# A recommendation tower: two more features looked up by matmul, and a new order of look-ups, layers and pair loads

**Profile.** The page is one execution under the profiler, slowest core; times in us unless marked ns, Lnnn a source line. Parts: engine busy times, 40 slices in busy tenths (PEclk is TensorE's granted clock), DMA queues, the critical chain, the costliest instruction groups (busy, mean ns, idle before and its releaser), DMA issues.

```text
span 535.6 us, 6733 instructions
## 1 busy us (share of the span) xinstructions
PE 436.2 (81%) x2320; PEld 352.3 (66%) x2320; DVE 296.5 (55%) x718; ACT 215.7 (40%) x480; POOL 314.2 (59%) x248
## 2 busy tenths in 40 slices
PE   0998779498788199898989359998998999989627
PEld 0876678477677187777678156776677675687526
DVE  3999759467586176576496235839297331322200
ACT  2335345425244242635342154546334443453202
POOL 6889806678586727586767606758773756460000
PEclk9999889988989779998999759999998999989958
DMA  8787684555558713592386621457273312430310
GB/s 216 180 236 214 165 202 112 143 142 131 122 142 184 179 39 83 126 222 77 89 196 165 158 48 54 136 130 194 62 187 75 96 49 54 103 79 1 80 27 1
DMA packets 40324, 65.60 MB, mean 122 GB/s; under 512 B 20489, under 2 KB 23177, under 8 KB 40292
## 3 DMA queue, kind: packets, MB, share of 16 engines
q1 hardware_dynamic: 32612, 49.45, 36.1%
q0 software_dynamic: 7680, 15.74, 12.4%
HBM read 56.63 MB, written 8.53 MB: 122 GB/s over the span
## 4 chain that ended last, share of the span: by engine, by line
PE 48%; DVE 18%; DMA 10%; SPq 8%; POOL 7%; ACT 5%; issue 5%; DVEq 0%; ACTq 0%
PE short_bank L523 17%; DVE one_hot L685 12%; PE long_bank L413 11%; PE long_bank L436 11%; POOL rows L376 7%; DMA whole_table<-in_tbl 6%; SPq L333 5%; DVE low_table L662 4%; PE short_bank L483 4%; PE long_bank L452 4%; ACT combined L569 2%; DMA scratch<-dots 2%; DMA rows<-in_tbl,all_ids 1%; SPq L319 1%; PE long_bank L467 1%
## 5 line engine op out<-in xcount | busy, mean ns | idle before, releaser
L376 POOL DMA_INDIRECT rows<-in_tbl,all_ids x240 | 313.4, 1306 | 164.7 <-issue 68.6
L685 DVE TENSOR_SCALAR one_hot<-spread_ids,chunk_row 128x512 fp32r<-128x512 int32 x368 | 151.6, 484 | 66.8 <-PE long_bank L413 65.2
L523 PE MATMUL short_bank<-combined 128*128 128x108 f32 x1024 | 136.9, 300 | 45.7 <-ACT combined L575 14.6
L413 PE MATMUL long_bank<-one_hot,high_table 125*128 125x512 f32 x368 | 149.3, 406 | 23.2 <-DVE one_hot L685 19.5
L523 PEld LDWEIGHTS short_bank<-combined 128*128 128x128 f32 x1024 | 134.4, 215 | 50.1 <-issue 33.0
L413 PE MATMUL long_bank<-one_hot,low_table 125*128 125x512 f32 x368 | 146.8, 399 | 0.0
L713 DVE COPY dots<-short_bank 32x108 f32<-32x108 f32 x256 | 69.6, 272 | 88.6 <-PE short_bank L523 75.2
L413 PEld LDWEIGHTS long_bank<-one_hot,high_table 125*128 125x128 f32 x368 | 71.3, 194 | 42.7 <-issue 24.7
L585 ACT COPY dots<-short_bank 32x108 f32<-32x108 f32 x256 | 61.4, 240 | 53.4 <-PE short_bank L523 49.4
L413 PEld LDWEIGHTS long_bank<-one_hot,low_table 125*128 125x128 f32 x368 | 71.3, 194 | 14.5
L547 ACT CAST high_table<-whole_table 125x1024 fp32r<-125x1024 f32 (+1 forms) x44 | 48.2, 1096 | 59.5 <-DMA whole_table<-in_tbl 59.3
(11 more groups left out here) (20 smaller groups left out, 111.3 us busy)
## 6 DMA issues: line engine op xcount, KB each, us to landing
whole_table<-in_tbl SPq DMA_DIRECT2D x36, 448.0 KB
spread_ids<-in_ids_by_feature SPq DMA_DIRECT2D x44, 256.0 KB, 4.6
scratch<-dots SPq DMA_DIRECT2D x32, 208.0 KB, 3.0
whole_table<-in_tbl SPq DMA_DIRECT2D x8, 560.0 KB
rows<-in_tbl,all_ids POOLq DMA_INDIRECT x240, 3.6
pairs<-scratch SPq DMA_DIRECT2D x96, 29.2 KB
whole_table<-in_tbl SPq DMA_DIRECT2D x36, 52.0 KB
scratch<-dots SPq DMA_DIRECT2D x32, 52.0 KB, 3.2
```

The source lines that it names most:

```text
L376: nc.gpsimd.indirect_dma_start(rows[:, t % 2, slot, :], None, tables[f][:, :], bass.IndirectOffsetOnAxis(ap=all_ids[:, t, slot - 1:slot], ...
L413: last = nc.tensor.matmul(long_use(job), table_parts[part][0:ROWS_K, s % TABLE_PLACES, c, :], one_hot[0:ROWS_K, (chunks_before(s) + c) % H ...
L523: last = nc.tensor.matmul(short_use(t, N_GROUPS + b)[:, q * SQUARE:(q + 1) * SQUARE], combined[:, t % 2, samples, :].rearrange("d j v -> d ...
L685: last = nc.vector.tensor_scalar(to, of, row, None, ALU.is_equal)
```

**Starting point.**

| stretch, us | what it holds | length | PE busy | DVE busy | granted clock | DMA share |
|---|---|---|---|---|---|---|
| 0 to 70 | look-ups of block 0 | 70 | 49.77 | 55.80 | 0.98 | 0.74 |
| 70 to 186 | tiles of block 0 | 116 | 87.21 | 73.94 | 0.90 | 0.61 |
| 186 to 314 | tiles of block 1 | 128 | 106.30 | 73.86 | 0.90 | 0.53 |
| 314 to 427 | tiles of block 2 | 113 | 105.63 | 70.62 | 0.96 | 0.43 |
| 427 to 499 | tiles of block 3 | 72 | 67.67 | 21.72 | 0.98 | 0.22 |
| 499 to 536 | stores, pair loads and layers of the last half block | 37 | 19.62 | 0.55 | 0.75 | 0.19 |

**Computes.**

```python
# B = 2048 samples, 26 features, vectors of 128; 1000 to 125000 rows a table
e = jnp.stack([tbl_0[ids[:, 0]], ..., tbl_25[ids[:, 25]]], axis=1)     # (B, 26, 128)
combined = jnp.concatenate([dense[:, None, :], e], axis=1)             # (B, 27, 128)
inter = jnp.einsum('bfd,bgd->bfg', combined, combined)[:, iu0, iu1]    # 351 pairs
h = jnp.concatenate([dense, inter, dense], axis=1)                     # (B, 607)
h = jnp.maximum(h @ W_top1 + b_top1, 0.0)                              # 512
h = jnp.maximum(h @ W_top2 + b_top2, 0.0)                              # 256
y = h @ W_top3                                                         # (B, 1)
```

**Modification.**

- Features 4 and 8 move from the gathers to the look-ups: 13 looked up with 112 chunks a block, 13 gathered. There are 20 places for one-hot matrices instead of 15, and the high part is made two look-ups ahead instead of three.
- Behind a block's first tile stand layers 1 and 2 of the block before and no look-ups; behind tiles 1 to 3 stand 4, 4 and 5 look-ups of the next block (layer 3 and the last piece of layer 2 behind tile 1).
- Looked-up vectors have one place of 512 columns, instead of a first half and a doubled second half; tile 0 of every block is moved into `combined` in three pieces.
- Dots are stored and loaded by whole blocks, except in the last block, by halves. The store comes after tile 3; two look-ups' loads go ahead of the wait for it, and the 12 pair loads go three at a time among the table loads. For the last half block ScalarE's queue issues half of the stores and pair loads.
- The transposes of the next tile come in one piece, after one step of the jobs. Gathers for tile t + 2 always wait for the dots of tile t.

```diff
-LOOKED_UP = {0: 1250, 2: 1250, 1: 1000, 5: 1000, 7: 1000, 9: 1000, 17: 1000, 20: 1000, 22: 1000, 24: 1000, 25: 1000}
+LOOKED_UP = {0: 1250, 1: 1000, 5: 1000, 7: 1000, 2: 1250, 4: 1250, 8: 1250, 9: 1000, 17: 1000, 20: 1000, 22: 1000, 24: 1000,
+             25: 1000}
-HOT_PLACES = 15
+HOT_PLACES = 20
-SPLIT_AHEAD = 3
+SPLIT_AHEAD = 2
-LOOKS_AFTER = [range(0, 2), range(2, 5), range(5, 8), range(8, N_LOOK)]
+LOOKS_AFTER = [range(0), range(0, 4), range(4, 8), range(8, N_LOOK)]
+FIRST_MOVES = [(0, 8), (8, 11), (11, N_LOOK)]
+STEPS_BEFORE_TURN = 1
-LEAD = [12, 12, 12, 5]
+LEAD = [HOT_PLACES, 10, 10, 10]
 def jobs_after(t):
-    if m == 0:
-        return look(1, LOOKS_AFTER[u])
...
-    third = outs(m - 2, THIRD) if m > 1 else []
-    return [third + outs(m - 1, [0, 1]) + look(m + 1, LOOKS_AFTER[0]),
-            outs(m - 1, [2]) + look(m + 1, LOOKS_AFTER[1]),
-            outs(m - 1, [3, 4]) + look(m + 1, LOOKS_AFTER[2]),
-            look(m + 1, LOOKS_AFTER[3]) + outs(m - 1, [5])][u]
+    looks = look(m + 1, LOOKS_AFTER[u])
+    if m == 0 or u > 1:
+        return looks
+    return outs(m - 1, range(5)) if u == 0 else outs(m - 1, [5]) + looks[:1] + outs(m - 1, THIRD) + looks[1:]
...
-        first_looked_up = sb("first_looked_up", [P, N_LOOK, HALF_COLS])
-        last_looked_up = sb("last_looked_up", [P, 2, N_LOOK, HALF_COLS])
+        looked_up = sb("looked_up", [P, N_LOOK, COLS])
...
         @block.sync
-                if u == PER_HALF and m < LAST:
-                    load_pairs(m, 0)
-                if u % PER_HALF == PER_HALF - 1:
-                    store_dots(m, u // PER_HALF)
-                    if m == LAST:
-                        load_pairs(m, u // PER_HALF)
                 looks = [of_block * N_LOOK + n for kind, of_block, n in JOBS[t] if kind == "look"]
-                for s in looks[:1]:
-                    load_ahead(s)
-                if u == PER_BLOCK - 1 and m < LAST:
-                    load_pairs(m, 1)
-                for s in looks[1:]:
-                    load_ahead(s)
+                v, last = unit_of(t)
+                if t + 1 < UNIT_ENDS[v]:
+                    for s in looks:
+                        load_ahead(s)
+                    continue
+                wait_for_dots(v)
+                if v < LAST:
+                    store(v, range(IN_QUAD))
+                    for s in looks[:2]:
+                        load_ahead(s)
+                    wait_for_scratch(v)
+                    per_look = -(-len(PAIR_LOADS) // len(looks[1:]))
+                    for i, s in enumerate(looks[1:]):
+                        if i > 0:
+                            load_ahead(s)
+                        load(v, PAIR_LOADS[i * per_look:(i + 1) * per_look])
+                elif v == LAST:
+                    store(v, range(IN_QUAD))
+                    wait_for_scratch(v)
+                    load(v, PAIR_LOADS)
+                else:
+                    store(v, range(IN_QUAD // 2))
+                    wait_for_scratch(v)
+                    load(v, PAIR_LOADS[0::2])
...
         @block.gpsimd
-                if layer_steps(t):
-                    pool.wait_ge(dots_done, (t + 1) * FILLS)
-                else:
-                    pool.wait_ge(turned_done, (t + 2) * N_GROUPS)
+                pool.wait_ge(dots_done, (t + 1) * FILLS)
                 gather(t + 2)
...
             def long_work(t):
+                steps = long_steps(JOBS[t])
+                if t + 1 < TILES:
+                    for _ in range(STEPS_BEFORE_TURN):
+                        next(steps, None)
+                    turn_tile(t + 1)
+                for _ in steps:
                     pass
```

More of the change, by code:

```diff
@@ L62 @@
 PAIR_SLICES = K_TILES - 1
-PAIR_LOADS = PAIR_SLICES * IN_QUAD
+PAIR_LOADS = [(k, j) for k in range(PAIR_SLICES) for j in range(IN_QUAD)]
 STORES = 2 * IN_QUAD
@@ L143, in moves_by, with unit_of, unit_tiles @@
 def moves_by(t):
-    return t + 1 + sum(t >= twice for twice in MOVED_TWICE)
+    return t + 1 + (len(FIRST_MOVES) - 1) * (t // PER_BLOCK + 1)
+def unit_of(t):
+    v = next(i for i, end in enumerate(UNIT_ENDS) if t < end)
+    return v, t - UNITS[v][0] * PER_BLOCK - UNITS[v][1] // P
+def unit_tiles(v):
+    return (UNITS[v][2] - UNITS[v][1]) // P
 def pair_rows():
@@ L231, in build @@
         dots_by_dve = sem("dots_by_dve")
-        scratch_stored = [sem(f"scratch_stored{h}") for h in range(2)]
-        pairs_loaded = [sem(f"pairs_loaded{h}") for h in range(2)]
+        scratch_stored = [sem(f"scratch_stored{i}") for i in range(3)]
+        pairs_loaded = [sem(f"pairs_loaded{i}") for i in range(3)]
         y_stored = sem("y_stored")
@@ L256, in group_views, with unit_dots, unit_scratch @@
                     short_use(t, g)[:, 0:n * P].rearrange("d (s p) -> d p s", s=n))
+        def unit_dots(v):
+            m, a, b = UNITS[v]
+            return dots[:, VECTORS * a // IN_QUAD:VECTORS * b // IN_QUAD].rearrange("p (v q) -> p v q", v=VECTORS)
+        def unit_scratch(v):
+            return block_scratch if v < LAST else half_scratch[v - LAST]
         def dots_views(t, b, j):
-            h, u = divmod(t % PER_BLOCK, PER_HALF)
+            v, u = unit_of(t)
             at = u * QUADS + b * PER_BANK
@@ L262, in dots_views, with stored, loaded, store_dots @@
                 "p (q c) -> p c q", q=PER_BANK)
-            return dots[j * BAND:(j + 1) * BAND, h, :, at:at + PER_BANK], of[:, j * VECTORS:(j + 1) * VECTORS, :]
-        def pairs_rows(h, k, j):
+            return unit_dots(v)[j * BAND:(j + 1) * BAND, :, at:at + PER_BANK], of[:, j * VECTORS:(j + 1) * VECTORS, :]
+        def stored(v):
+            return scratch_stored[max(0, v - LAST + 1)], STORES * 16 * (v + 1 if v < LAST else 1)
+        def loaded(v):
+            return pairs_loaded[max(0, v - LAST + 1)], len(PAIR_LOADS) * 16 * (v + 1 if v < LAST else 1)
+        def store_dots(v, j):
+            a, r = j * BAND, VECTORS - WRAP_SPRAY
+            of, to = unit_dots(v), unit_scratch(v)
+            return [(to[:, j, 1:VECTORS, :], of[a:a + BAND, 1:VECTORS, :]),
+                    (to[r:VECTORS, j, VECTORS:WRAPPED, :], of[a + r:a + VECTORS, 0:REACH, :])]
+        def load_pairs(v, k, j):
             step = IN_QUAD * WRAPPED + 1
             at = step * F_PER_K * k + j * WRAPPED + 1
-            own = scratch[h].rearrange("f j g q -> (f j g) q")[at:at + step * F_PER_K]
-            return own.rearrange("(f k) q -> f k q", k=step)[:, 0:REACH]
+            of = unit_scratch(v).rearrange("f j g q -> (f j g) q")[at:at + step * F_PER_K]
+            of = of.rearrange("(f k) q -> f k q", k=step)[:, 0:REACH]
+            quads = unit_tiles(v) * QUADS
+            to = UNITS[v][1] + j * quads
+            return pairs[0:K_PAIRS, k, to:to + quads], of
         @block.sync
@@ L308, in load_weights, with wait_for_dots, store, wait_for_scratch @@
                     sp.dma_start(bias2[:], b2.rearrange("(k p) -> p k", p=P)).then_inc(weights_loaded, 16)
[L310 to L327, removed]
-                    sp.wait_ge(job_done, NUMBER["out", m - 1, LAYER1 - 1] + 1)
[L330 to L334, removed]
+            def wait_for_dots(v):
+                sp.wait_ge(dots_by_act, UNIT_ENDS[v] * FILLS)
+                sp.wait_ge(dots_by_dve, UNIT_ENDS[v] * FILLS)
+                if 0 < v < LAST:
+                    sp.wait_ge(*loaded(v - 1))
+            def store(v, js):
+                for j in js:
+                    for to, of in store_dots(v, j):
+                        sp.dma_start(to, of).then_inc(stored(v)[0], 16)
+            def wait_for_scratch(v):
+                sp.wait_ge(*stored(v))
+                if 0 < v <= LAST + 1:
+                    m = UNITS[v][0]
+                    sp.wait_ge(job_done, NUMBER["out", m - 1, LAYER1 - 1] + 1)
+            def load(v, which):
+                for k, j in which:
+                    to, of = load_pairs(v, k, j)
+                    sp.dma_start(to, of).then_inc(loaded(v)[0], 16)
             sp.dma_start(all_ids[:], ids_by_tile).then_inc(ids_loaded, 16)
@@ L416, in look_up @@
                                                     stop=(c == CHUNKS[n] - 1 and part == LOW))
-                    if h == 0:
-                        last.then_inc(half_used, 1)
-                last.then_inc(job_done, 1)
+                        if c == part_chunks[-1]:
+                            last.then_inc(half_used if h == 0 else job_done, 1)
+                        yield
             def layer1(v, o):
@@ L431, in layer1 @@
                     if o == 0 and k == 1:
-                        for h in range(a // HALF_COLS, b // HALF_COLS):
-                            pe.wait_ge(pairs_loaded[h], (m + 1) * PAIR_LOADS * 16)
+                        pe.wait_ge(*loaded(v))
                     rows_k = P if k == 0 else K_PAIRS
@@ L483, in turn_tile, with long_steps @@
                         last = nc.tensor.transpose(short_use(t, g)[:, q * P:(q + 1) * P], rows[:, t % 2, slot, :], identity[:])
```

(116 more changed lines are left out.)

29 lines of the change are left out of this document (12 added, 17 removed).

**Estimate beforehand.** It took TensorE's work plus waits at block ends to bound the look-up blocks, and VectorE the start. Start +11, blocks -13, -11, +3, -1 and tail -5 summed to -16 us, giving 524 us, range 503 to 548.

**Outcome.** The kernel now needs 4.6% more time.

The changed kernel is slower: 565.98 us (median of 10 runs) against 542.19 us for the kernel before on the same chip, a ratio of 1.0458 with a 95% interval of 1.0421 to 1.0495. Ratios in this text are taken from fast runs alone, so they are not exactly the quotients of the medians. The profiled execution spans 558.4 us, against 535.6.

What follows compares the result with a forecast made beforehand.

Steps and rivals of the forecast that it cites:

- The features' price: Four blocks: 20 more chunks each at 0.46 us add 36.5 us on TensorE; 32 fewer transposes give back about 4.
- the sum by blocks: Start about +11 us, first block -13, second -11, third +3, fourth -1, tail -5: together -16 us.
- the floor of TensorE's work: Blocks with look-ups: TensorE's own work, 88 us in the first (look-ups 51, dots about 30, transposes 7), 110 in the second.
- The start: Before the first block's dots: bound by VectorE, 20 more one-hots and two splits, about +11 us.
- The tail: Kernel's end: last pair load started 14 us after the stores; two queues sharing stores and loads give -5 us.
- The waits that the order was to remove: Block ends: stores and 12 pair loads precede the next table load, delaying look-up, copy and move; two waits, 14.6 and 13.6 us.
- The way named to the other side: VectorE too slow, nine look-up tiles each wait some 3 us, clock sinks, about 550 us; no separate chance given.

**Why the prediction was wrong.**

The forecast was 524 us, 3% faster; the kernel took 565.98 us, 4.6% slower. **The main cause is the two added looked-up features: with the new order and the old 11 features the kernel took 522.07 us, a ratio of 0.9726 to the kernel before, and with all 13 the ratio is 1.0458. The features cost 7.3 points (a point is 1% of the time before), some 39 us, and the new order's gain of 2.7 points, some 15 us, is too small to pay for them.**

- **The features' price was nearly right, for a partly different reason.** The forecast put 36.5 us of added matmuls less 4 us of saved transposes on TensorE, about 33 us, against some 39 measured. By the traces of the new order with 11 and with 13 features TensorE is busy 28 us longer (436.2 to 464.1 us), and waits 18 us longer for one-hots (33.7 to 51.6), which the forecast did not price; some other waits shrank, and the spans differ by 40 us. In the old order, with 13 places for one-hots instead of 15, the features alone took 590.13 us, a ratio of 1.098.
- **The step that failed is the sum by blocks, and in it the gain of the order.** For the first two blocks with look-ups the forecast added a small allowance for waits to the floor of TensorE's work, 88 + 15 and 110 + 7; for the third it took 116, which is 6 over the same floor of 110. The blocks took 115.3, 130.3 and 132.0 us instead of 103, 117 and 116. TensorE was busy for 94.4, 112.8 and 115.4 us and idle for 20.9, 17.5 and 16.7. So the floors were 15 us too low in all and the idle time 27 us too small: the forecast cut TensorE's idle time in these blocks from 57 us before to 28, and it stayed at 55. With the old 11 features the order left 43. Said otherwise, a sum of -16 us with some 33 us for the features stands for a gain of some 49 us by the order, and by itself the order gained some 15.
- **The floor could have been tried on the kernel before.** The same sum for its first block (92 chunks at 0.46 us, dots and transposes) gives an estimate of about 80 us, where its trace shows 87.2 us of TensorE work. Part of the work runs at the lower of TensorE's two clock levels (1.2 GHz, a granted clock of 0.5): the mean granted clock was 0.90 there and 0.94 to 0.97 in these blocks after.
- **The start was right in part by luck.** The forecast gave it 11 us for the features; it grew by 12.9, of which the features make 6.9 and the order by itself 6.0. The tail (-5 forecast, -5.1 measured) was right.
- **The waits that the order was to remove did go, and others came.** TensorE's waits for moves and copies into `combined` fell from 28.2 to 8.7 us; outside the start its waits for one-hots rose from 1.3 to 27.3, and those for VectorE's copies of dots from 7.0 to 15.3 over the span. The forecast counted the first and had no term for the others. Its account of the first (behind the pair loads the look-up, its copy and the move run late) was also off, since it was not the look-up that was late. At the second block's end of the kernel before, the last look-up was copied out at 297.40 us; ScalarE then waited 10.14 us for the table of a later look-up, whose high part stands ahead of the move in its order:

```profile
297.40 0.37 ACT L555 COPY first_looked_up<-long_bank 128x256 f32<-128x256 f32 x1
...
308.18 1.05 ACT L547 CAST high_table<-whole_table 125x1024 fp32r<-125x1024 f32 x1 [10.14 <-DMA whole_table<-in_tbl]
309.13 2.57 ACT L569 COPY combined<-first_looked_up 128x1408 f32<-128x1408 f32 x1
```

- **The way named to the other side came in kind.** It was that VectorE cannot deliver one-hots in time, some 3 us in each of nine look-up tiles, that the clock sinks with it, and about 550 us. Outside the start TensorE waits 27.3 us for one-hots, 3.0 us a tile on average; that the size fits is luck, for 18.5 of it are three waits at the block ends, and the time came out 16 us longer still. The clock as a whole did not sink: its mean is 0.956 after and 0.923 before. VectorE's pace is only a part of the reason: with every second one-hot left out the kernel took 534.39 us (ratio 0.9955) and kept the three waits at the block ends (5.8 to 6.1 us each); and in the changed kernel VectorE itself stood idle for 56.8 us waiting for high parts of tables and 17.0 us waiting for ids.
- **Where the waits come from.** One source is that the change makes high parts two look-ups ahead instead of three, so that a high part is made only after the look-up two before it has ended. With three ahead the kernel took 545.75 us (ratio 1.017): VectorE's waits for high parts fell to 14.4 us, TensorE's waits for copies of dots from 15.3 to 1.5, and outside the start one wait for one-hots of 7.4 to 8.3 us was left in each block. The other is that the dots of a whole block are now stored at its end, about 2.1 MB in eight stores (four of 416 and four of 104 KB), together with pair loads, tables and ids. Issuing the stores on another engine's queue changed nothing (ratio 1.0473, and 1.015 with high parts three ahead). Taking most of the stores' data away in two of the three blocks, with high parts three ahead, gave 528.56 us (0.9853 against 1.017), and the long wait for one-hots went from exactly those two block ends. The forecast looked at the order of issues in SyncE's queue and not at the data behind them.

The Trainium skill, page "DMA: Bandwidth & Descriptors", section "Issuing engines are not separate DMA queues", says that DMAs started by different engines run on the same 16 DMA engines, so that another issuing engine saves only time on the sequencer. The runs agree: moving the stores to GpSimd's queue left the time where it was, and moving fewer bytes did not. The same page, section "Specifications", gives about 358 GB/s as the limit of HBM for one core. The traces stay well below it: at the first block's end, with the stores on GpSimd's queue, the DMA engines were at a share of 0.86 to 1.03 with 201 to 229 GB/s of dots, tables, ids, gathers and pair rows, so for this mix the measured rate is the one to plan with.

Left open: how much of the features' 39 us could be hidden by a better placement of the stores, how the two fewer places for one-hots add to the 9.8 points in the old order, and what high parts three ahead would give the new order with 11 features, where VectorE waits for high parts as long (59.3 us). Stores by half blocks in the new order were not tried.

**What to carry to other kernels.**

Before you trust a sum of one engine's work, work it out for the kernel before and compare it with the trace, in busy time and in idle time. When work moves onto the busiest engine, price it twice: its own time, and the time of the engines that feed it, link by link (here load, high part, low part, one-hot, matmul); a feeder that is busy for 61% of the span can still be late, because its own inputs are released by the consumer two steps back. When loads are late, look at the DMA share of that stretch before moving issues about: here, at a share of 0.86 to 1.03, another queue changed nothing and fewer bytes did (bytes at another time were not tried), and a store gathered up to one moment was a burst on the loads behind it. Separate a bundle of edits by running it without one of them: one run showed that this one held a gain of 2.7% and a loss of 7.3 points.

**What the runs showed of the hardware.**

- An issue takes longer behind a burst of data: one load of ids holds SyncE's queue for a median of 347 ns, and for up to 2907 ns behind the eight stores. Those stores of 416 and 104 KB took 9.60 us to issue, eight of half the size 4.5 us before (160.83 to 165.33 us). With most of the data of the four large ones left out the eight took 3.57 us, and the ids behind them 0.43.
- A wait moved is not a wait removed: with the ids ahead of the stores VectorE's wait for ids fell by 14.6 us, its wait for high parts rose by 12.4 us, and the time stayed.
- A one-hot of 512 columns took 485 ns on average, and ten in a row took 4.05 us, 0.41 us each. A chunk on TensorE took 0.46 us before (20 in 9.13 us) and 0.48 after (18 in 8.62 us). With 0.15 us a chunk for the low part (67.9 us for 448 chunks) VectorE needs some 0.56 us a chunk and is the slower of the two within a run of look-ups.
- A wait costs more than its idle time: after TensorE had been idle at the first block's end, the granted clock from 187 to 192 us was 0.50, the lower of its two levels, and 16 matmuls of a look-up took 6.12 us there, against 3.77 us at 244.98 us.

The issue rows of ids after, by their tile:

```profile
L312 SPq DMA_DIRECT2D spread_ids<-in_ids_by_feature x52: 327/347/2907, 1.2 to 443.4; - x52
```
